# B's rows in column groups and loaded through ScalarE's queue, refills moved in SyncE's order, and the last pass ended in pairs

**Profile.** How to read it: one execution, slowest core, us unless ns; L and a number is a source line. 1 busy time by engine, 2 the same in 40 slices (tenths; PEclk the granted TensorE clock), 3 DMA queues, 4 the chain that set the end, 5 groups by cost and what they waited for, 6 DMA issues and landing times.

```text
span 2655.0 us, 48911 instructions
## 1 busy us (share of the span) xinstructions
PE 2483.1 (94%) x13442; PEld 2094.3 (79%) x13442; DVE 2207.0 (83%) x3740; ACT 2187.8 (82%) x4109; POOL 1998.0 (75%) x2185
## 2 busy tenths in 40 slices
PE   5668999999999999999999999999999999999987
PEld 4557888888888888888888888888888888887775
DVE  7999888897979889797988979889797988978631
ACT  4768889898988979798898988889898898988643
POOL 4777778787877877887787788778787887878622
PEclk8789999999999999999999999999999999999998
DMA  7532333332333333333233333324333333333232
GB/s 267 183 104 79 133 108 110 114 128 102 120 129 108 113 113 120 113 120 133 86 126 110 123 117 116 127 91 136 98 126 123 104 123 102 133 107 112 92 129 82
DMA packets 105502, 315.81 MB, mean 119 GB/s; under 512 B 11520, under 2 KB 28800, under 8 KB 104704
## 3 DMA queue, kind: packets, MB, share of 16 engines
q1 hardware_dynamic: 105152, 311.84, 34.4%
HBM read 294.49 MB, written 20.45 MB: 119 GB/s over the span
## 4 chain that ended last, share of the span: by engine, by line
PE 41%; DVE 23%; issue 15%; ACT 14%; POOL 5%; DVEq 1%; ACTq 0%; DMA 0%; POOLq 0%; SPq 0%
PE bank L1027 24%; DVE h L1290 13%; PE ysum L1060 7%; ACT decay L840 4%; POOL drive L626 3%; PE bank L966 3%; PE bank L1014 3%; ACT L692 2%; DVE raw_a L1241 2%; DVE bank L1174 1%; DVE bank L1203 1%; PE bank L1040 1%; PE bank L991 1%; PE bank L952 1%; PE bank L940 1%
## 5 line engine op out<-in xcount | busy, mean ns | idle before, releaser
L1290 DVE TENSOR_TENSOR_SCAN h<-decay,state,drive 128x256 f32<-128x256 f32 x2048 | 1378.9, 731 | 197.6 <-ACT decay L840 170.9
L626 POOL TENSOR_TENSOR drive<-b_all,du 128x512 f32<-128x512 f32 x1024 | 1307.4, 1288 | 275.6 <-DVE h L1290 273.1
L840 ACT ACTIVATE decay<-delta,a_neg 128x256 f32<-128x256 f32 x2048 | 876.1, 467 | 153.7 <-DVE h L1290 120.9
L1060 PE MATMUL ysum<-ident,h 128*128 128x128 f32 x4096 | 534.3, 277 | 75.7 <-DVE h L1290 59.5
L1060 PEld LDWEIGHTS ysum<-ident,h 128*128 128x128 f32 x4096 | 477.6, 143 | 137.9 <-DVE h L1290 71.9
L1027 PE MATMUL bank<-b_hi,ring 128*128 128x512 f32 x1024 | 413.9, 404 | 18.6 <-POOL b_lo L586 9.4
L586 POOL TENSOR_TENSOR a_lo<-raw_a,a_hi 128x1024 fp32r<-128x1024 f32 x128 | 305.2, 2386 | 155.5 <-ACT a_hi L812 140.0
L1027 PE MATMUL bank<-a_hi,ring 128*128 128x512 f32 x1024 | 407.4, 398 | 10.7 <-DVE u L1174 9.8
L1027 PE MATMUL bank<-b_lo,ring 128*128 128x512 f32 x1024 | 402.6, 393 | 0.0
L1027 PE MATMUL bank<-a_lo,ring 128*128 128x512 f32 x1024 | 400.2, 391 | 0.0
L1014 PE MATMUL bank<-fx,ring 128*128 128x512 f32 x1024 | 285.5, 414 | 15.9 <-DVEq L1231 6.1
(11 more groups left out here) (99 smaller groups left out, 3339.5 us busy)
## 6 DMA issues: line engine op xcount, KB each, us to landing
ring<-w_scratch SPq DMA_DIRECT2D x320, 512.0 KB, 3.2
b_all<-b_scratch SPq DMA_DIRECT2D x128, 512.0 KB, 5.1
ring<-w_scratch SPq DMA_DIRECT2D x64, 256.0 KB, 2.7
stage<-in_w_ffn SPq DMA_DIRECT2D x20, 512.0 KB, 9.7
w_scratch<-in_w_ffn SPq DMA_DIRECT2D x20, 512.0 KB, 10.7
xT<-in_x_t SPq DMA_DIRECT2D x32, 256.0 KB, 2.7
x_tok<-in_x SPq DMA_DIRECT2D x32, 256.0 KB, 5.1
xr_old<-xr_new SPq DMA_DIRECT2D x16, 512.0 KB, 4.2
```

The source lines that it names most:

```text
L626: nc.gpsimd.tensor_tensor(drive[:, j % PAIRS], b_all[:, st:st + 2, :], du[:, g:g + 1, :].broadcast_to([P, 2, T]), ALU.mult).then_inc(drive ...
L840: nc.scalar.activation(decay[decay_slot(t)][:, k], delta[:, g, :], ACT.Exp, scale=a_neg[:, g, st:st + 1]).then_inc(decay_done, 1)
L1060: mm = nc.tensor.matmul(ysum[:, g % 2, c, :], h[:, i % HS, k, c * P:(c + 1) * P], ident[:], start=(i % 8 == 0 and k == 0 and c == 0), stop ...
L1290: nc.vector.tensor_tensor_scan(h[:, i % HS, 2 * second + k, :], decay[decay_slot(t)][:, k], drive[:, j % PAIRS, k, :], state[:, b, g, st:s ...
```

**Starting point.**

- time, median of 3 runs: 2653.44 us (2652.9 to 2657.75)
- the profiled execution: 2656.75 us, span 2655.0 us
- busy PE / PEld / DVE / ACT / POOL: 94% / 79% / 83% / 82% / 75%
- DMA: 315.81 MB, mean 119 GB/s
- issues of `b_all` loads: 128 of 512 KB each, 5.1 us from issue to landing
- issues of ring loads: 320 of 512 KB, 3.2 us to landing; 64 of 256 KB, 2.7 us

**Computes.**

```python
xh, z = split(x @ W_in + b_in)                  # 2 x 4096 x 512 each
u = silu(causal_conv4(xh) + conv_b)
Bmat = (u @ W_x + b_x)[..., 16:]                # 16 numbers a token
delta = softplus(u @ W_dt + b_dt)
h[t] = exp(delta[t] * A) * h[t-1] + delta[t] * Bmat[t] * u[t]    # 512 x 16 states
y = (h.sum(-1) + u * D) * silu(z)
x = layernorm(x + y @ W_out + b_out)
f = silu(x @ w1.T * s1) * (x @ w2.T * s2)
f = gelu(f @ h1.T * s_h1)
f = gelu(f @ h2.T * s_h2)
out = layernorm(x + f @ w3.T * s3)
```

**Patch.** There are three parts. First, the projection of B writes four column groups of TensorE: group c holds 16 rows (padded to 32) for a quarter of the 256 tokens, so the tile in PSUM is 128 x 64 and not 16 x 256; the weights and the bias are padded and repeated to suit. SyncE stores the rows in four transfers, and the four loads of `b_all` are issued by ScalarE, at ages of its own, after waits for the stores and for GpSimd's last use. Second, the refills 1, 12, 13 and 14, and the first load of x transposed, stand later in SyncE's order, and loads and copies of the start wait for GpSimd's progress themselves. Third, in block 15 the last Gelu is made in two pairs of 512-token blocks, each followed by its casts; the low part of the last pair is made by VectorE; and the final normalisation of batch 1 is made by VectorE, with its own semaphore, while ScalarE makes that of batch 0.

```diff
@@ ACT_AT
+    ("LOAD_B", 0, 0): -5, ("LOAD_B", 0, 1): -3, ("LOAD_B", 0, 2): -1, ("LOAD_B", 0, 3): 1, 
+    ("LOAD_B", 1, 0): 27, ("LOAD_B", 1, 1): 29, ("LOAD_B", 1, 2): 31, ("LOAD_B", 1, 3): 33, 
-    ... ("SP_IN", 0, 0): -6,
+    ... ("SP_IN", 0, 0): -9,
@@ SP_AT
-    ("LOAD_XT", 0): -36, ... ("LOAD_B", 0, 0): -6, ("LOAD_B", 0, 1): -4, ("LOAD_B", 0, 2): -2, ("LOAD_B", 0, 3): 0,
-    ("LOAD_B", 1, 0): 26, ("LOAD_B", 1, 1): 34, ("LOAD_B", 1, 2): 32, ("LOAD_B", 1, 3): 36, ... ("REFILL", 1): 90,
-    ("REFILL", 12): 122, ("REFILL", 13): 122, ("REFILL", 14): 127,
+    ("LOAD_XT", 0): -35, ... ("REFILL", 1): 92,
+    ("REFILL", 12): 128, ("REFILL", 13): 128, ("REFILL", 14): 129,
@@ tiles
-        w_b = sb("w_b", [P, G, NS])
+        w_b = sb("w_b", [P, G, 2 * NS])
-        b_b = sb("b_b", [NS, 1])
+        b_b = sb("b_b", [P, 1])
-        b_rows = sb("b_rows", [NS, T])
+        b_rows = sb("b_rows", [P, T // 4])
@@ SyncE
-                            sp.dma_start(b_scratch, b_rows[:]).then_inc(b_stored, 16)
-                            sp.wait_ge(b_stored, 16 * n + 16)
-                            sp.sem_inc(sp_passed, 1)
-                        for q in range(NQ):
-                            e = due(p, t, SP_AT["LOAD_B", b, q])
-                            if e is not None:
-                                n = 2 * e + b
-                                wait(sp, drive_done, 2 * STEPS * (n - 1) + 2 * ((G - 1) * NQ + q) + 2)
-                                sp.dma_start(b_all[:, q * Q:(q + 1) * Q, :], ...).then_inc(b_loaded[q], 16)
+                            for c in range(4):
+                                sp.dma_start(b_scratch[:, c * T // 4:(c + 1) * T // 4],
+                                             b_rows[2 * NS * c:2 * NS * c + NS, :]).then_inc(b_stored, 16)
-                        sp.wait_ge(o_ready, 2 * TB * e + 2 * TB)
+                        sp.wait_ge(o_ready, 2 * TB * e + (TB if is_last(e) else 2 * TB))
+                            if is_last(e) and b == 1:
+                                sp.wait_ge(o_last, TB)
+                        sp.wait_ge(drive_done, RELOAD_AT[i])
                         load_piece(i + STAGES)
+                            sp.wait_ge(drive_done, PERIOD * p + t)
                             copy_chunk(COPY_AT.index(PERIOD * p + t))
@@ GpSimd
             def low_part(e, layer, k):
+                if is_last(e) and layer == 2 and k == KH // 2 - 1:
+                    return
@@ ScalarE
-                wait(act, b_stored, 16 * (2 * e + b))
-                nc.scalar.activation(b_rows[:], src[:NS, 0:T], ACT.Identity, bias=b_b[:]
+                wait(act, b_stored, 64 * (2 * e + b))
+                nc.scalar.activation(b_rows[:], src[:, 0:T // 4], ACT.Identity, bias=b_b[:]
+            def load_b(e, b, q):
+                n = 2 * e + b
+                act.wait_ge(b_stored, 64 * n + 64)
+                act.sem_inc(act_passed, 1)
+                if not is_first(n):
+                    act.wait_ge(drive_done, 2 * STEPS * (n - 1) + 2 * ((G - 1) * NQ + q) + 2)
+                act.dma_start(b_all[:, q * Q:(q + 1) * Q, :],
+                              b_scratch[q * Q:(q + 1) * Q, :].rearrange("(o n) t -> o n t", o=1)
+                              .broadcast_to([P, Q, T])).then_inc(b_loaded[q], 16)
+            def curve_pairs(e):
+                o0 = CURVED[-1][0]
+                for k in range(2):
+                    part = range(o0 + 2 * k, o0 + 2 * k + 2)
+                    wait_all_freed(act, e, [("H2", o) for o in part])
+                    both = raw_a[:, part[0]:part[0] + 2, :]
+                    nc.scalar.activation(both, both, ACT.Gelu).then_inc(curved[1], 1)
+                    act.wait_ge(curved[1], len(CURVED) * e + len(CURVED) + k)
+                    for o in part:
+                        nc.scalar.copy(a_hi[:, o, :], raw_a[:, o, :]).then_inc(high[2], 1)
+                act.preload_act_table_set(EXP_LN)
+                away[0] = False
-                for c in range(2 * TB):
+                for c in range(TB if is_last(e) else 2 * TB):
                     part = xr_old[:, c // TB, c % TB]
@@ TensorE
                     for k in range(G):
-                        mm = nc.tensor.matmul(dst[:NS, 0:T], w_b[:, k, :], u[:, b, k, :],
-                                              start=(k == 0), stop=(k == G - 1))
+                        for c in range(4):
+                            mm = nc.tensor.matmul(dst[2 * NS * c:2 * NS * (c + 1), 0:T // 4], w_b[:, k, :],
+                                                  u[:, b, k, c * T // 4:(c + 1) * T // 4],
+                                                  start=(k == 0), stop=(k == G - 1),
+                                                  tile_position=(0, 2 * NS * c), skip_group_check=True)
-                    pe.wait_ge(low[2], KH * e + 2 * j + 2)
+                    if is_last(e) and j == 3:
+                        pe.wait_ge(low_last, 1)
+                    else:
+                        pe.wait_ge(low[2], KH * e + 2 * j + 2)
@@ VectorE
+                if is_last(e):
+                    dve.wait_ge(high[2], KH * e + KH)
+                    nc.vector.tensor_tensor(a_lo[:, KH - 2:, :], raw_a[:, KH - 2:, :], a_hi[:, KH - 2:, :].bitcast(F32),
+                                            ALU.subtract).then_inc(low_last, 1)
+            dve.wait_ge(rs_ready2, LAST + 1)
+            for c in range(TB):
+                nc.vector.tensor_scalar(xr_old[:, 1, c], xr_old[:, 1, c], rs2[:, 3, TB + c:TB + c + 1],
+                                        rs2[:, 4, TB + c:TB + c + 1], ALU.mult, ALU.add).then_inc(o_last, 1)
```

More of the change, by code:

```diff
@@ L51 @@
 ACT_AT = {
-    ("XH", 0, 0): -27, ("YSUM", 0, 0): 20, ("Z", 0, 0): 9, ("SP_IN", 0, 0): -6,
+    ("LOAD_B", 0, 0): -5, ("LOAD_B", 0, 1): -3, ("LOAD_B", 0, 2): -1, ("LOAD_B", 0, 3): 1,
+    ("LOAD_B", 1, 0): 27, ("LOAD_B", 1, 1): 29, ("LOAD_B", 1, 2): 31, ("LOAD_B", 1, 3): 33,
+    ("XH", 0, 0): -27, ("YSUM", 0, 0): 20, ("Z", 0, 0): 9, ("SP_IN", 0, 0): -9,
     ("SP_OUT", 0, 0): -5, ("XH", 0, 1): -26, ("YSUM", 0, 1): 34, ("Z", 0, 1): -5, ("SP_IN", 0, 1): 3,
@@ L85 @@
 SP_AT = {
[L86 to L89, removed]
+    ("LOAD_XT", 0): -35, ("LOAD_XT", 1): 5, ("STORE_B", 0): -8, ("LOAD_X", 0): -40, ("STORE_B", 1): 26, ("LOAD_X", 1): 0, "MOVE_X1": 111, "STORE": 167, ("REFILL", 0): 81, ("REFILL", 1): 92,
     ("REFILL", 2): 86, ("REFILL", 3): 99, ("REFILL", 4): 104, ("REFILL", 5): 104, ("REFILL", 6): 104,
     ("REFILL", 7): 105, ("REFILL", 8): 106, ("REFILL", 9): 108, ("REFILL", 10): 113, ("REFILL", 11): 115,
-    ("REFILL", 12): 122, ("REFILL", 13): 122, ("REFILL", 14): 127, ("REFILL", 15): 131, ("REFILL", 16): 135,
+    ("REFILL", 12): 128, ("REFILL", 13): 128, ("REFILL", 14): 129, ("REFILL", 15): 131, ("REFILL", 16): 135,
     ("REFILL", 17): 136, ("REFILL", 18): 137, ("REFILL", 19): 137, ("REFILL", 20): 140, ("REFILL", 21): 142,
@@ L371, in build @@
         o_ready = sem("o_ready")
+        low_last = sem("low_last")
+        o_last = sem("o_last")
         o_stored = sem("o_stored")
@@ L435, in is_first, with is_last @@
             return isinstance(n, int) and n <= 0
+        def is_last(e):
+            return isinstance(e, int) and e == LAST
         @block.sync
@@ L801, in curve @@
                 raw = raw_b if layer == 1 else raw_a
+                if ends_in_pairs(e, layer, k):
+                    curve_pairs(e)
+                    return
                 part = CURVED[k]
@@ L806, in curve, with ends_in_pairs @@
                 away[0] = True
+            def ends_in_pairs(e, layer, k):
+                return is_last(e) and layer == 2 and k == len(CURVED) - 1
+            def curve_pairs(e):
[10 more added lines that the diff above has]
+                away[0] = False
             def curved_high(e, layer, o):
@@ L861, in period @@
                             take_b(e, b)
+                        for q in range(NQ):
+                            e = due(p, t, ACT_AT["LOAD_B", b, q])
+                            if e is not None:
+                                load_b(e, b, q)
                         e = due(p, t, ACT_AT["ROOT", b])
@@ L1359 @@
         "w_in": rows_in(given["W_in"]), "w_dt": rows_in(given["W_dt"]), "w_out": rows_in(given["W_out"]),
-        "w_b": rows_in(given["W_x"])[:, :, NS:],
-        "b_b": given["b_x"][NS:].reshape(NS, 1),
+        "w_b": _np.pad(rows_in(given["W_x"])[:, :, NS:], ((0, 0), (0, 0), (0, NS))),
+        "b_b": _np.tile(_np.pad(given["b_x"][NS:], (0, NS)), 4).reshape(P, 1),
         "vectors": _np.concatenate([v.transpose(1, 0, 2).reshape(P, -1) for v in by_channel], axis=1),
```

**Predicted.** No single engine was taken to set the time in the steady part (chain: PE 41%, DVE 23%, ACT 14%). The terms 3 - 1 - 5.6 = -3.6 us gave 2650 us, between 2633 and 2674.

**Outcome.** Run time went up by 2.6%.

The changed kernel takes 2726.12 us (median of 4 runs, 2718.25 to 2730.72) against 2654.49 us of the kernel before (4 runs, 2652.9 to 2657.75): 1.0265 times as long, 95% interval 1.0244 to 1.0286. The forecast was 2650 us, between 2633 and 2674.

What follows compares the result with a forecast made beforehand.

Steps and rivals of the forecast that it cites:

- the term for the projection of B: Projection of B on TensorE: overlapping column groups remove some of the 27.8 us ScalarE waits for it; -1 us.
- the later refills: Ring refills moved later on SyncE: should not hurt, since no ring load appears among the longest waits; no cost counted.
- ScalarE's issues: ScalarE: 128 issues, 46.6 us, less 5 us from smaller evictions; chain share gives +6 us, half hidden, so +3 us.
- The strongest way to be slower: Issues and the wait for stored rows stall ScalarE where VectorE awaits decays; about 2667 us; chance of slower 0.32.
- The end: Kernel end: halved Gelu, subtraction on VectorE, half the matmuls following, -4.6 us; batch 1's normalisations beside batch 0's, -1 us.

**Why the prediction was wrong.**

The prediction said 2650 us, a small gain: 3 us lost on ScalarE for 128 issues, 1 us won on the projection of B, 5.6 us won at the end. The kernel took 2726.12 us. The sum priced the work that moved, and nothing in it could grow to 72 us. The step that failed most is the term for the projection of B: -1 us for four times as many matmuls prices the time of these matmuls and puts what they add to the length of TensorE's program at nothing. A second step failed beside it, the later refills put at nothing. What both left out is the loop's jump back, where an engine stands until its next instructions have been brought.

**The main cause is the place of TensorE's loop in its program; it costs 58 of the 72 us.** The change replaces 4 matmuls of B's projection by 16. In the traces each of these is two matmul and two weight-load records, so 96 instructions more run in each period, and 336 more stand ahead of the loop. By that the loop's first instruction came to lie just ahead of the end of a fetched block. At a jump TensorE then stands 2.48 us, executes 15 records (7 matmuls and 8 weight loads), and stands 4.44 us more until the next block has come (4.1 to 4.9 us at the eleven jumps); the clock granted is then 0.50, the level of 1.2 GHz, for a while, and 16 matmuls that took 3.62 us take 5.78. TensorE's queue brings ten packets in a pass instead of nine. With 24 semaphore increments, for which nothing waits, set ahead of the loop it brought nine again, and the changed kernel took 2668.38 us. With 80 set ahead of the loop of the kernel before, it stopped at the same record, and its periods took 163.88 us instead of 156.65.

The Trainium skill, page "Runtime: NRT & Kernel Launch", section "Instruction fetch mechanics", states that an engine's instructions come in blocks of 16 KiB, 256 instructions, that prefetch is purely sequential, and that a taken branch whose target is not in the current window of two such pages "forces a DMA fetch of the target page before execution can continue". The traces agree: TensorE's instruction packets are 16384 bytes, and one begins 1.5 to 3.3 us behind each jump of the loop in the kernels before and after. The 80 instructions were worked out from the block of 256 and hit the same record.

**"The later refills should not hurt", because no ring load was among the longest waits: this step failed.** They cost 24 us: with the loop's place mended, 2668.38 us with the refills late and 2644.1 us with them, and the first load of x transposed, at their old ages. Nobody waits for the refills themselves: among the waits of the changed kernel's trace there is none for a ring load. They now stand behind SyncE's load of x, which waits for GpSimd, and go out with it, three at once, just as the engines jump back. SyncE's timeline before and after shows it:

```profile
1713.20 3.96 SPq L467 DMA_DIRECT2D ring<-w_scratch  x2
...
1723.56 0.32 SPq L467 DMA_DIRECT2D ring<-w_scratch  x1
...
1725.13 0.40 SPq L521 DMA_DIRECT2D x_tok<-in_x  x1
```

The changed kernel:

```profile
1774.35 0.41 SPq L516 DMA_DIRECT2D x_tok<-in_x  x1
1774.91 2.50 SPq L471 DMA_DIRECT2D ring<-w_scratch  x3
```

TensorE's branch is at 1721.2 us in the kernel before and at 1774.1 us in the changed one. In the changed kernel SyncE issues 256 KB and three times 512 KB within some 3 us of it. VectorE stood 5.7 us a jump with the refills late and 3.6 us with them back, both with the loop's place mended; 2 us at eleven jumps are some 22 us. In these two traces the twelve looped periods take 1900.0 and 1869.5 us, while period 2, which is written out, takes 154.6 us in both: the late refills cost only where the program jumps. Behind the loop the kernel with the refills back takes 5.2 us longer (301.8 against 296.6); why stays open.

In the 3.5 us behind one such branch of VectorE the DMA engines are 0.97 busy with the refills late and 0.68 with them back. That VectorE's instructions come late behind these transfers is argued from this and not shown: the instructions of the engines other than TensorE come through one more queue, 14, and the trace does not tell which of its packets are VectorE's. The last packet of that queue ahead of VectorE's first instruction began some 2.1 us behind VectorE's branch in the kernel before and 3.4 to 4.5 us in the changed one.

**ScalarE's issues: right in kind, too low.** An issue took 331 ns, near the 364 assumed. Some 3 us were put on the path; with the rest of the trouble out of the way the kernel took 2644.1 us with the loads in ScalarE's order and 2633.33 with them on SyncE, so about 11. One step of ScalarE (`SP_IN`, moved three half steps earlier by the change) went back with them, so the 11 us are for both; in period 2, away from the jumps, it is 154.61 against 153.30 us. The runs of the first spread over 12 us, so this number is rough. The strongest way to be slower that was named, ScalarE stalled by 20 us, is not what happened.

**The projection of B, its time alone: the direction right, the size far off.** From its first to its last record the projection took 1.90 us before and 0.65 us after (medians of 32): column groups overlap. ScalarE's wait for it, 27.8 us in all, is gone. With the loop's place mended and loads and refills back, a looped period takes 155.28 us instead of 156.65, 16 us over the loop. TensorE's loop does not lie at the old place there, but period 2, written out, gains the same (153.30 against 154.67 us), so the place is not what earns it. How much of it the column groups earn, and how much the smaller eviction or the four stores, was not separated.

**The end: right in size, not in all of its working.** 5.6 us were forecast. From the first scan of period 15, the last with a scan, to the end the changed kernel needs 297.6 us instead of 304.1, and from the start of the last scan 146.7 instead of 153.7; the four trial kernels with the same end need 147.0 to 149.8, so the end is worth 4 to 7 us. The subtraction took 1.23 us on VectorE, near the 1.3 estimated. But only half of the 32 matmuls that stood behind the subtraction was to follow, and 64 matmuls of the product with w3 follow the last hidden matmuls, 7.68 us; in exchange Gelu, casts and subtraction are off the chain, hidden beside them.

By the runs the 71.6 us add up like this: column groups, eviction, stores and end -21.4 (2633.3), loads through ScalarE +10.8 (2644.1), refills at the jump +24.3 (2668.4), place of TensorE's loop +57.7 (2726.1). The steps were taken in this order only; the loop's place alone, with loads and refills back, cost 61 us (2694.8 against 2633.3). In both comparisons the 24 increments' own time is on the mended side.

**What to carry to other kernels.**

Before adding instructions to an engine whose program loops, look at the trace where the loop jumps back: idle time that ends in "issue", and an instruction packet shortly before its end, mean that the place of the loop in the program counts, and a few harmless instructions ahead of it are a cheap experiment. Leave the microseconds around the jump free of transfers that could go out earlier, even if nobody waits for them. When looped periods slow down and written-out periods of the same work do not, the work is not the cause.

**What the runs showed of the hardware that was not expected.**

- A jump of the loop costs even in the kernel before: VectorE took 3.8 us from its branch to its next instruction at each jump (median), and TensorE idled 1.12 us at the one shown.
- Semaphore increments are not free in an engine's program: 80 of them on TensorE ran 0.15 us apart, 12 us in all, and the matmuls behind them waited.
- Four column groups of 64 columns made the whole projection 2.9 times as fast (0.65 us against 1.90), though each matmul record takes 219 ns against 379 and there are four times as many.
